# Forming the weight tile in one VectorE instruction, and scaling each head on ScalarE

## The edit

The constants of the factorisation are rescaled so that the maximum is taken between the row broadcast and the column scalar: one VectorE instruction forms `W` as max(`R_bc`, column scalar of `BS`) times adjacency. The tile `RS` and ScalarE's instructions for it are gone. ScalarE now scales a finished head from PSUM into `z` (two buffers), in four instructions; VectorE adds `z` to `acc` in one instruction, one slot later. TensorE's head h waits for ScalarE's scaling of head h-2. In slot 0 ScalarE scales the last head of the batch before ahead of the `xT` copy.

```diff
--- before.py
+++ after.py
-    FLOOR = 2.0 ** -60
-    LOG_FLOOR = -60 * math.log(2.0)
-    S_MAX = 1e38
+    LIFT = 2.0 ** 60
+    LOG_LIFT = 60 * math.log(2.0)
...
-        row_inv = sb("row_inv", [P, NC])
-        RS = sb("RS", [P, NT, NC, N])
+        row_inv = [sb(f"row_inv{n}", [P, NC]) for n in range(2)]
+        z = [sb(f"z{n}", [P, NC, D]) for n in range(2)]
...
-            def rs_tiles(b, h):
-                q = b[0]
-                if h in (0, FIRST):
-                    act.wait_ge(s_rbc[q][h // FIRST], b[1] * 16 + 16)
-                if h == 0:
-                    wait(act, s_bs, b, 1, 1)
-                for jc in range(NC):
-                    wait(act, s_w, b, H * NC, (h - NT) * NC + jc + 1)
-                    act.activation(RS[:, h % NT, jc, :], R_bc[q][:, h, :], ACT.Copy,
-                                   scale=BS[q][:, jc, H + h:H + h + 1]).then_inc(s_rs, 1)
-
...
+            def scale_head(b, h):
+                wait(act, s_sum, b, 2 * H, 2 * h + 2)
+                wait(act, s_norm, b, H, h - 1)
+                for ic in range(NC):
+                    a = act.activation(z[h % 2][:, ic, :], head_out(h, slice(0, D))[:, ic // 2, ic % 2, :], ACT.Copy,
+                                       scale=row_inv[h % 2][:, ic:ic + 1])
+                a.then_inc(s_z, 1)
...
-                    ahead = (b, h + AHEAD) if h + AHEAD < H else (after(b), h + AHEAD - H)
+                    if h > 0:
+                        scale_head(b, h - 1)
+                    elif not is_batch(b, 0):
+                        scale_head(after(b, -1), H - 1)
                     if h == 0 and not final:
                         xt_copy(after(b))
-                    if h == 0 and is_batch(b, 0):
-                        rs_tiles(b, AHEAD - 1)
-                    if h + AHEAD < H or not final:
-                        rs_tiles(*ahead)
                     if not is_batch(b, 0):
-                        if h == 0:
+                        if h == 1:
                             tanh(after(b, -1))
...
-                    wait(pe, s_norm, b, H, h - 1)
+                    wait(pe, s_z, b, H, h - 1)
...
-                dve.tensor_scalar(R_rows[:], row_exp[0:H, :], 1.0, None, ALU.min).then_inc(s_clamp, 1)
+                dve.tensor_scalar(R_rows[:], row_exp[0:H, :], LIFT, None, ALU.min).then_inc(s_clamp, 1)
...
-                    wait(dve, s_rs, b, H * NC, h * NC + jc + 1)
-                    dve.scalar_tensor_tensor(out=W[h % NP][:, jc, :], in0=RS[:, h % NT, jc, :],
-                                             scalar=FLOOR, in1=adjT[q][:, jc, :],
+                        wait(dve, s_bs, b, 1, 1)
+                    if h in (0, FIRST) and jc == 0:
+                        dve.wait_ge(s_rbc[q][h // FIRST], b[1] * 16 + 16)
+                    dve.scalar_tensor_tensor(out=W[h % NP][:, jc, :], in0=R_bc[q][:, h, :],
+                                             scalar=BS[q][:, jc, H + h:H + h + 1], in1=adjT[q][:, jc, :],
                                              op0=ALU.max, op1=ALU.mult).then_inc(s_w, 1)
 
-            def add_head(b, h):
-                q = b[0]
+            def invert_sums(b, h):
                 wait(dve, s_head, b, H, h + 1)
+                wait(dve, s_z, b, H, h - 1)
                 wait(dve, s_sum, b, 2 * H, 2 * h)
                 sums = head_out(h, slice(D, D + 1))
                 dst = row_sum[:].rearrange("p (a c m) -> p a c m", a=2, m=1)
@@ -813,20 +807,19 @@
                                       ALU.is_equal)
                 dve.tensor_scalar(dst, sums, TINY, None, ALU.max).then_inc(s_sum, 1)
                 wait(dve, s_sum, b, 2 * H, 2 * h + 1)
-                dve.reciprocal(row_inv[:], row_sum[:]).then_inc(s_sum, 1)
-                wait(dve, s_sum, b, 2 * H, 2 * h + 2)
+                dve.reciprocal(row_inv[h % 2][:], row_sum[:]).then_inc(s_sum, 1)
+
+            def add_head(b, h):
+                q = b[0]
+                wait(dve, s_z, b, H, h + 1)
                 if h == 0:
                     wait(dve, s_xconst, b, 1, 1)
                 elif h == MEAN_HEAD + 1:
                     wait(dve, s_empty, b, 1, 1)
                 else:
                     wait(dve, s_norm, b, H, h)
-                for ic in range(NC):
-                    v = head_out(h, slice(0, D))[:, ic // 2, ic % 2, :]
-                    base = x_const[q] if h == 0 else acc[q]
-                    n = dve.scalar_tensor_tensor(out=acc[q][:, ic, :], in0=v, scalar=row_inv[:, ic:ic + 1],
-                                                 in1=base[:, ic, :], op0=ALU.mult, op1=ALU.add)
-                n.then_inc(s_norm, 1)
+                base = x_const[q] if h == 0 else acc[q]
+                dve.tensor_tensor(acc[q][:], z[h % 2][:], base[:], ALU.add).then_inc(s_norm, 1)
...
-                    add_first = final or is_batch(b, 0) and h == 0
+                    first = is_batch(b, 0) and h == 0
                     if h == stats_slot + 1 and not is_batch(b, 0):
                         wait(dve, s_y, after(b, -1), 2, 2)
 
                     if final and h == stats_slot + 1:
                         variance(after(b, -1))
-                    if add_first and not (final and h == H - 1):
-                        add_head(b, h)
-                    if add_first and not final:
+                    if first:
                         row_bias_of(after(b))
+                    if final and h < H - 1:
+                        invert_sums(b, h)
                     if h + AHEAD < H:
                         weights(b, h + AHEAD)
                     elif not final:
                         weights(after(b), h + AHEAD - H)
                     if not final:
                         prepare(after(b), h)
-                    if not add_first:
-                        add_head(b, h)
-                    if h == 0 and not add_first:
+                    if h > 0:
+                        add_head(b, h - 1)
+                    elif not first:
+                        add_head(after(b, -1), H - 1)
+                    if not final:
+                        invert_sums(b, h)
+                    if h == 0 and not first and not final:
                         row_bias_of(after(b))
                     if not is_batch(b, 0):
                         if h == stats_slot:
@@ -899,7 +896,7 @@
                             variance(after(b, -1))
                         if h == (stats_slot + 1 if final else stats_slot + 2):
                             shift(after(b, -1))
-                    if h == MEAN_HEAD:
+                    if h == MEAN_HEAD + 1:
                         add_mean(b)
...
```

More of the change, by code:

```diff
@@ L56, in graph_attention_resnorm @@
     COLS = D + 1
-    NT = 2
     NP = 4
@@ L189, in graph_attention_resnorm @@
         s_xhalf = sem("x_half_ready")
-        s_rs = sem("rs_tiles_ready")
         s_w = sem("weight_tiles_ready")
@@ L195, in graph_attention_resnorm @@
         s_sum = sem("row_sum_steps")
+        s_z = sem("head_scaled")
         s_empty = sem("neighbourless_rows_added")
@@ L291, in spread_R @@
                     wait(sp, s_rst, b, 16, 16)
-                    wait(sp, s_rs, b, H * NC, -H * NC)
+                    wait(sp, s_w, b, H * NC, -H * NC)
                 heads = slice(0, FIRST) if part == 0 else slice(FIRST, H)
@@ L517, in _ @@
             mean_copy((0, 0))
-            rs_tiles((0, 0), 0)
             proj_copy((0, 0), 6)
-            for h in range(1, AHEAD - 1):
-                rs_tiles((0, 0), h)
             batches(act, body)
@@ L698, in _ @@
             step(dve.memset(row_scale[0:H, :], SLOPE - 1.0))
-            step(dve.memset(row_scale[K0:K0 + 2 * H, :], SLOPE - 1.0))
-            step(dve.memset(row_scale[K0:K0 + H, :], 1.0))
+            step(dve.memset(row_scale[K0:K0 + 2 * H, :], 1.0 - SLOPE))
+            step(dve.memset(row_scale[K0:K0 + H, :], SLOPE))
             step(dve.tensor_scalar(row_negscale[:], row_scale[:], -1.0, None, ALU.mult))
-            step(dve.memset(row_shift[K0:K0 + 2 * H, :], LOG_FLOOR))
-            step(dve.memset(row_shift[K0:K0 + H, :], -LOG_FLOOR))
+            step(dve.memset(row_shift[K0:K0 + 2 * H, :], LOG_LIFT))
+            step(dve.memset(row_shift[K0:K0 + H, :], 0.0))
             dve.wait_ge(s_qk, 2 * 16)
@@ L730, in _ @@
                                    ALU.add, ALU.mult))
+            step(dve.tensor_scalar(row_const[:, 4:5], row_const[:, 4:5], LOG_LIFT, None, ALU.add))
             def v_copy():
@@ L786, in bs_copy @@
                 wait(dve, s_bs_ps, b, 1, 1)
-                wait(dve, s_rs, b, H * NC, -H * NC)
+                wait(dve, s_w, b, H * NC, -H * NC)
                 wait(dve, s_head, b, H, -H)
@@ L790, in bs_copy @@
                 dve.tensor_copy(G[q][:, :, :, D], v[:, :, K0:K0 + H])
-                dve.tensor_scalar(BS[q][:], v[:, :, K0:K0 + 2 * H], S_MAX, None, ALU.min).then_inc(s_bs, 1)
+                dve.tensor_copy(BS[q][:], v[:, :, K0:K0 + 2 * H]).then_inc(s_bs, 1)
             def weights(b, h):
```

(4 more changed lines are left out.)

## What the kernel has to compute

```python
feat_proj = (feats @ fc_w + fc_b).reshape(bs, n, HEADS, dim).transpose(0, 2, 1, 3)
q = feat_proj @ q_w + q_b
k = feat_proj @ k_w + k_b
masked = q + jnp.swapaxes(k, -1, -2) + (1.0 - adj_mat[:, None]) * NEG
attn = softmax(leaky_relu(masked, 0.01), axis=-1)
out = attn @ feat_proj                       # per head, then heads side by side
out = sigmoid(out @ fp_w + fp_b + feats)
result = layernorm(x + out)
```

## The kernel as it stood

| what | value |
|---|---|
| time, median of 3 runs | 670.35 us (668.34 to 670.48) |
| the runs' lowest time, beside the span of the profiled execution | 668.34 us, 668.3 us |
| TensorE (PE) busy | 624.4 us, 93% |
| VectorE (DVE) busy | 602.1 us, 90% |
| ScalarE (ACT) busy | 513.5 us, 77% |
| GpSimd (POOL) busy | 53.3 us, 8% |
| mean granted TensorE clock | 0.990 |
| the chain that ended last, by engine | DVE 43%, ACT 18%, issue 16%, DMA 8%, SPq 7%, PE 6% |

### Its profile

The page is one execution under the profiler, slowest core; times in us unless marked ns, Lnnn a source line. Parts: engine busy times, 40 slices in busy tenths (PEclk is TensorE's granted clock), DMA queues, the critical chain, the costliest instruction groups (busy, mean ns, idle before and its releaser), DMA issues.

```text
span 668.3 us, 15224 instructions
## 1 busy us (share of the span) xinstructions
PE 624.4 (93%) x4587; PEld 537.4 (80%) x4587; DVE 602.1 (90%) x1729; ACT 513.5 (77%) x1172; POOL 53.3 (8%) x57
## 2 busy tenths in 40 slices
PE   5799999998999989999899989999899998999994
PEld 3378988887888878888788878888788887888894
DVE  4688998988999988998989989999899998999997
ACT  2668697777978867888678878778797786879852
POOL 1200001010100201001010200102001020100101
PEclk9989999999999999999999999999999999999998
DMA  5726044180533507253170533607163260625001
GB/s 135 186 51 175 1 147 77 39 168 18 158 63 115 106 2 174 46 158 64 41 165 15 158 64 127 94 9 181 33 158 63 87 134 1 164 42 153 23 1 32
DMA packets 66756, 60.66 MB, mean 91 GB/s; under 512 B 36361, under 2 KB 62226, under 8 KB 64658
## 3 DMA queue, kind: packets, MB, share of 16 engines
q1 hardware_dynamic: 58258, 51.79, 29.0%
q0 software_dynamic: 8448, 8.39, 8.7%
HBM read 55.71 MB, written 4.46 MB: 90 GB/s over the span
## 4 chain that ended last, share of the span: by engine, by line
DVE 43%; ACT 18%; issue 16%; DMA 8%; SPq 7%; PE 6%; DVEq 1%; ACTq 1%; POOL 0%; POOLq 0%
DVE W L800 24%; ACT RS L451 12%; DVE acc L827 9%; SPq L281 6%; DMA adjT<-adj_in 5%; ACT G L434 5%; PE ps_head L642 2%; DVE acc L836 2%; DVE row_inv L816 2%; DMA R_dram<-R_rows 2%; PE ps_proj L604 2%; DVE k_max L769 2%; DVEq L244 1%; DVE row_sum L814 1%; SPq L295 1%
## 5 line engine op out<-in xcount | busy, mean ns | idle before, releaser
L642 PEld LDWEIGHTS ps_head<-G,W 128*128 128x128 f32 x4096 | 471.4, 192 | 54.3 <-issue 42.6
L642 PE MATMUL ps_head<-G,W 128*128 128x129 f32 x4096 | 481.9, 276 | 16.0 <-DVE acc L827 11.1
L800 DVE SCALAR_TENSOR_TENSOR W<-RS,adjT 128x512 f32<-128x512 f32 x512 | 335.1, 716 | 30.1 <-ACT RS L451 16.1
L451 ACT ACTIVATE RS<-R_bc,BS 128x512 f32<-128x512 f32 x512 | 330.6, 763 | 1.8 <-DVE W L800 1.8
L434 ACT ACTIVATE G<-ps_proj,BS 128x128 f32<-128x128 f32 x496 | 136.9, 421 | 31.0 <-DVE BS L791 24.6
L827 DVE SCALAR_TENSOR_TENSOR acc<-ps_head,row_inv,acc 128x128 f32<-128x128 f32 x444 | 125.1, 345 | 6.2 <-DVE row_inv L816 2.5
L604 PE MATMUL ps_proj<-V,xT 128*128 128x512 f32 x256 | 120.3, 593 | 0.0
L604 PEld LDWEIGHTS ps_proj<-V,xT 128*128 128x128 f32 x256 | 43.8, 191 | 31.2 <-issue 28.7
L469 ACT ACTIVATE result<-y,mean_rstd,rstd 128x128 f32<-128x128 f32 x60 | 24.7, 483 | 54.7 <-DVE mean_rstd L862 54.7
L363 POOL TENSOR_TENSOR rstd<-var_eps,minus_half 128x4 f32<-128x4 f32 x15 | 15.5, 1033 | 579.3 <-DVE var_eps L858 579.3
L424 ACT ACTIVATE row_exp<-ps_misc,row_bias,row_scale 48x512 f32<-48x512 f32 x16 | 12.4, 775 | 50.3 <-DVE row_bias L776 50.3
(11 more groups left out here) (83 smaller groups left out, 174.3 us busy)
## 6 DMA issues: line engine op xcount, KB each, us to landing
R_bc<-R_dram SPq DMA_DIRECT2D x16, 1536.0 KB, 7.7
adj_in<-in_adj POOLq DMA_DIRECT2D x16, 512.0 KB, 5.7
R_bc<-R_dram SPq DMA_DIRECT2D x16, 512.0 KB, 4.3
x_in<-in_x SPq DMA_DIRECT2D x16, 256.0 KB, 2.9
out<-result SPq DMA_DIRECT2D x15, 256.0 KB, 2.3
adjT<-adj_in SPq DMA_TRANSPOSE x64, 6.0
fcw<-in_L_gnn_fc_w SPq DMA_DIRECT2D x2, 256.0 KB, 4.0
fpw<-in_L_gnn_fp_w SPq DMA_DIRECT2D x1, 512.0 KB, 5.8
```

The source lines that it names most:

```text
L451: act.activation(RS[:, h % NT, jc, :], R_bc[q][:, h, :], ACT.Copy, scale=BS[q][:, jc, H + h:H + h + 1]).then_inc(s_rs, 1)
L642: m = pe.matmul(ps_head[h % 2][:, ic // 2, o:o + COLS], W[h % NP][:, jc, ic * P:(ic + 1) * P], G[b[0]][:, jc, h, :], start=jc == 0, stop=j ...
L800: dve.scalar_tensor_tensor(out=W[h % NP][:, jc, :], in0=RS[:, h % NT, jc, :], scalar=FLOOR, in1=adjT[q][:, jc, :], op0=ALU.max, op1=ALU.mu ...
```

## Forecast, written ahead of the run

TensorE (93%) and VectorE (90%) were taken to bound the kernel together. VectorE sheds 29 us net, but TensorE's waits fall only from 2.0 to 1.6 us a batch; 6 to 11 us gained gives 661 us, range 640 to 680.

## Measured

Run time went down by 2.7%.

The kernel after takes 651.32 us (median, 650.74 to 652.15) beside 670.41 us for the kernel before in the same comparison: ratio 0.9731, 95% interval 0.9714 to 0.9749, 19 us faster.

What follows compares the result with a forecast made beforehand.

Steps and rivals of the forecast that it cites:

- VectorE lost 1.99 us to the product tile: Around the turn of the batch read, before the change: VectorE was said to wait 1.99 us for ScalarE's product tile.
- no longer waits for product tiles: On VectorE after the change: waits for product tiles were to end, beside 29 us less work, 1.8 us a batch.
- about 1.3 us for xT and 0.3 us at head 0, 1.6 us in place of 2.0: TensorE's expected waits per batch after the change, for the xT copy and at head 0, against 2.0 us before.
- 0.4 to 0.7: Forecast gain in us a batch from shorter TensorE waits, or 6 to 11 us in all.
- left as slack: Most of VectorE's remaining saving, out of 1.8 us a batch, was to end as VectorE idle time in TensorE's own slots.
- VectorE's balance: VectorE's work: 58 us less for adding heads, 29 us more for weight instructions, 29 us less net.
- the 56 ns for a scalar from SBUF: Added to each of 512 weight instructions on VectorE: 345 ns with such a scalar against 289 ns with a constant.
- the xT copy behind the last head's scaling: ScalarE's queue at batch start: with late sums, key rows come 2.5 us later every batch, about 682 us; slower had chance 0.26.

## Afterwards

### Why the prediction was right, and where it was not

The forecast was 661 us within 640 to 680, faster with a chance of 0.62; 651.32 us was measured. Direction and range held; the gain was 19 us where 6 to 11 us were forecast.

*The main cause.* In the kernel before VectorE stood still for about 2 us at the turn of its loop over pairs of batches; busy for 602 of 668 us it couldn't make that up at once, and TensorE paid: every second batch took 41.0 us instead of 38.8. The change doesn't remove the pause (2.15 us in the trace after). It takes 38 us of work from VectorE, which then has its weight tiles and inverses ready early enough that TensorE hardly waits, and every batch takes 38.2 us. Three runs show it. The kernel before with nothing but VectorE's loop written out took 648.39 us, 20 us less, as much as the change brings. With the loop written out in both kernels the change is worth 1 us (647.39 against 648.39 us). In the 13 batches in the middle of the run it then saves 6.2 us, where with the loop it saves 21; 4.7 us are lost ahead of them. So some 15 of the 21 us hang on the turn of the loop, and 6 come of VectorE's lighter load without it. And with idle additions put back on VectorE in the kernel after, its loop kept, so that it was busy for 609.1 instead of 564.1 us, the time was 677.30 us: the gain hangs on VectorE's freed time.

*Step that failed: "VectorE lost 1.99 us to the product tile", and so "no longer waits for product tiles".* The trace names ScalarE's product tile as the releaser of that gap, and I took it at its word. It was the loop's turn: the gap stands there after the change too, as "issue", and it went when only VectorE's loop was written out, with the product tiles still made. The trace of the kernel before had the answer: two of the head's four product tiles were done at 313.94 us, before VectorE fell idle at 314.70, and VectorE's sequencer had taken its loop's branch at 313.66 and came to its next instruction only at 316.47. The pause also came once in a pair of batches, about every 80 us, and not at the same place of the batch between.

*Step that was mis-sized: TensorE's waits after the change, "about 1.3 us for xT and 0.3 us at head 0, 1.6 us in place of 2.0".* In the profile after, TensorE waits 0.17 to 0.52 us for xT and not at all at head 0 in the batches of the loop. The last head's sums, which came 3.1 us behind the head's end before (310.07 to 313.16 us), came 0.1 to 0.5 us behind it after: the forecast had VectorE earlier by some microseconds and still late, and it was no longer late at all. The 13 batches in the middle of the run became 1.6 us shorter each, not 0.4 to 0.7 (the waits named give 0.4; for the 0.7 the forecast names no term). VectorE's busy time fell by 2.4 us a batch there (477.6 to 445.8 us), so most of it was paid, and not left as slack.

*Right: VectorE's balance.* The addition was to fall by 58 us and fell by 56.6 (143.1 to 86.5 us); the weight instruction was to cost 56 ns more and costs 48 (25 us); 29 us net were forecast, and these two rows give 32. VectorE's whole busy time fell by 38.0 us, 602.1 to 564.1.

*Luck, in part.* That the change came out clearly faster hangs for the most part on a pause that the forecast took for something else: with the loop written out in both kernels the change is worth 1 us. And the 56 ns for a scalar from SBUF came from two rows that differ in more than the scalar: one instruction reads PSUM, the other forms a sum besides. That 48 ns were measured is near them, and isn't to their credit.

*Right, as a danger: the xT copy behind the last head's scaling.* With the idle additions on VectorE, TensorE waited 18.5 us for xT in all, and the kernel was slower than before the change. At about the same VectorE load and without a loop's turn, the old arrangement took 648.39 us and the new one 663.05: the new one bears a late VectorE less well.

*Not foreseen: the halves depend on each other.* The weight instruction alone took 671.85 us beside 668.57 us for the kernel before: there VectorE doesn't pause at the turn, but has 30 us more work in all. The scaling on ScalarE alone, with the product tiles kept, took 794.97 us: ScalarE and VectorE waited for each other in turn, and VectorE alone waited 203 us for product tiles. A first-batch wait of 5.4 us for ScalarE's scaling, seen in no estimate, cost back about 2 us.

### What to carry to other kernels

Look for idle time that comes once in each turn of a loop before believing the releaser named beside it: see when that releaser was done, and how long after the loop's branch the engine's sequencer goes on. Writing out the loop of the one engine that has no time to spare is a change of two lines, and here it was worth as much as a new division of work between two engines. A change that frees an engine at 90% can pay, as here, through the pauses which that engine can then make up, so price the pauses as well as the instructions; and where work moves to another engine's queue, ask what stands behind it there when the first engine is late.

### What the runs showed of the hardware that was not expected

A pause of 1.9 to 2.2 us in VectorE at each turn of its loop, with a packet on the instruction queue at its start, in the kernels before and after, and none in the one with only the weight instruction changed (one packet in 430 us instead of 30): a loop need not pause at its turn, and what makes it do so is open. In the kernel before, the sequencers of the other engines went on within 0.25 us of the end of their loops' branches (ScalarE's 0.2 us, that of TensorE's weight loads 0.06 us) where VectorE's took 2.7 to 2.9 us; in the kernel that both made product tiles and scaled on ScalarE, ScalarE's took 2.4 to 3.3 us. The other engines kept their loops in all runs, so what their turns cost in time isn't shown.
